# A 77-row matmul operand pair padded to 128 rows, with the steps of four engines rearranged

### What does this kernel compute?

```python
topv, topi = jax.lax.top_k(scores, K_TOP)            # 32 of 77, 4 heads
probs = jax.nn.softmax(topv, axis=-1)
attn_mean = attn.mean(axis=1)                        # tokens x 77
c_t = jnp.einsum('btg,bgd->btd', attn_mean, V)
c_t = c_t * text_mask[..., None]
x = layernorm(x_text, g_norm_in, b_norm_in)
scale_in, shift_in = jnp.split(c_t @ W_film_in + b_film_in, 2, axis=-1)
x = x * (1.0 + mod_gate * scale_in) + mod_gate * shift_in
y = s4d(x, log_dt, A_re, A_im, C_re, C_im, D_skip)   # FFT convolution
scale_out, shift_out = jnp.split(c_t @ W_film_out + b_film_out, 2, axis=-1)
y = y * (1.0 + mod_gate * scale_out) + mod_gate * shift_out
```

### What was edited?

AT and VW get 128 rows in place of 77. Two memsets in s_consts write zeros to rows 64 to 127 once, and the copies of ScalarE still write rows 0 to 76 of each batch, the first of them after the memsets. The film matmuls name the whole tiles, so they now run over 128 rows; a zero row adds nothing. The orders of all four engines are rearranged, the most in the first third (the openings are shown, later parts are cut).

```diff
--- before.py
+++ after.py
@@ ORDER, "pe", opening @@
-        center0/0 s_k0 var0/0 weigh0/0 s_pc0 s_m0 score0/0 center0/1 score1/0 weigh1/0 var0/1 s_vw score2/0 vw/0
-        s_w1 weigh2/0 score3/0 s_kern0 s_trig weigh3/0 s_ufly attnT/0 s_kern1 s_kern2 s_kern3 film_in/0 s_pexp
-        s_psin0 score0/1 weigh0/1 s_freq xt/0 score1/1 weigh1/1 dft/0 s_parg0 s_t1 s_qsin center0/2 s_wup mix/0
-        s_qarg weigh2/1 s_qexp score2/1 vw/1 weigh3/1 film_pre/0 top2/0 idft/0 score3/1 center1/0 var0/2 vw/2
-        center0/3 s_bup s_plag score0/2 film_out/0 var1/0 attnT/1 film_in/1 film_pre/1 xt/1 score1/2 dft/1 ffn_up0/0
...
+        s_k0 s_qsin center0/0 var0/0 s_pexp s_m0 s_trig center0/1 weigh2/1 score0/0 score1/0 s_vw score2/0 s_w1
+        var0/1 s_plag score3/0 attnT/0 vw/0 s_kern0 s_kern1 film_in/0 score0/1 center0/2 s_kern2 weigh3/1 s_kern3
+        score1/1 s_freq xt/0 dft/0 score2/1 s_t1 film_pre/0 score3/1 idft/0 s_wup var0/2 top2/0 center0/3 s_pc3 x1/2
+        s_bup vw/1 weigh1/2 s_psin2 center1/0 score0/2 var1/0 weigh1/1 film_out/0 attnT/1 film_in/1 film_pre/1
+        score1/2 xt/1 mix/0 dft/1 s_parg0 s_coef s_t2 ffn_up0/0 ffn_up1/0 score2/2 x1/0 s_qexp mix/2 s_masks
...
@@ ORDER, "act", opening @@
-        s_kgen0 s_qlag center0/0 var0/0 s_m0 center0/1 s_vw score0/0 var0/1 s_trig score1/0 s_plag score2/0 s_qexp
-        s_qsin s_psin0 s_psin1 s_cols score3/0 vw/0 s_pexp s_psin2 s_psin3 s_kern1 attnT/0 s_kern3 score0/1 s_freq
...
+        s_kgen0 s_qlag center0/0 var0/0 s_m0 s_pexp score0/0 s_trig center0/1 score1/0 s_plag s_vw score2/0 var0/1
+        s_qsin s_qexp score3/0 s_psin0 s_psin1 attnT/0 vw/0 s_kern1 s_psin2 s_psin3 s_cols s_kern3 score0/1 s_freq
...
@@ ORDER, "dve", opening @@
-        s_consts s_kgen0 s_masks s_k0 s_qarg var0/0 s_coef score0/0 score1/0 score2/0 s_w1 s_parg0 var0/1 score3/0
-        s_parg1 weigh3/0 s_qc s_pc0 s_pc1 s_pc2 s_pc3 s_cols s_kern1 s_kern3 film_in/0 score0/1 score1/1 mix/0
...
+        s_kgen0 s_k0 s_masks s_consts s_qarg var0/0 s_coef score0/0 score1/0 score2/0 s_w1 s_parg0 var0/1 score3/0
+        weigh3/0 s_qc s_pc0 s_pc1 s_parg1 s_pc2 s_pc3 s_cols s_kern1 s_kern3 film_in/0 score0/1 score1/1 mix/0
...
@@ ORDER, "pool" @@
-        weigh1/1 weigh2/1 weigh3/1 var0/2 s_dhigh mix/1 s_dlow weigh0/2 weigh1/2 weigh2/2 s_v1 k1/0 weigh3/2 mix/2
-        var0/3 weigh0/3 weigh1/3 weigh2/3 weigh3/3 k1/1 mix/3 k1/2 k1/3
+        weigh1/1 weigh2/1 weigh3/1 s_dhigh s_dlow mix/1 weigh0/2 var0/2 weigh1/2 weigh2/2 weigh3/2 k1/0 k1/1 mix/2
+        weigh0/3 s_v1 weigh1/3 weigh2/3 weigh3/3 var0/3 mix/3 k1/2 k1/3
@@ storage @@
-        wvf, VW = sb("wvf", [DC, 4 * D]), sb("VW", [SK, 2, 4 * D])
+        wvf, VW = sb("wvf", [DC, 4 * D]), sb("VW", [P, 2, 4 * D])
...
-        ASUM, AT = sb("ASUM", [P, 2, NT, SK]), sb("AT", [SK, 2, S])
+        ASUM, AT = sb("ASUM", [P, 2, NT, SK]), sb("AT", [P, 2, S])
...
@@ -844,14 +843,18 @@
                     last.then_inc(s["exps_done"], 1)
                 elif step == "attnT":
                     act.wait_ge(s["attnT_ready"], b + 1)
+                    if b == 0:
+                        act.wait_ge(s["pads_ready"], 1)
                     if b >= 2:
                         act.wait_ge(s["film_out_ready"], 2 * (b - 1))
-                    a(AT[:, b % 2, :], bank("attnT", b)[0:SK, :], ACT.Copy).then_inc(s["attnT_copied"], 1)
+                    a(AT[0:SK, b % 2, :], bank("attnT", b)[0:SK, :], ACT.Copy).then_inc(s["attnT_copied"], 1)
                 elif step == "vw":
                     act.wait_ge(s["vw_ready"], b + 1)
+                    if b == 0:
+                        act.wait_ge(s["pads_ready"], 1)
                     if b >= 2:
                         act.wait_ge(s["film_out_ready"], 2 * (b - 1))
-                    a(VW[:, b % 2, :], bank("vw", b)[0:SK, :], ACT.Copy).then_inc(s["vw_copied"], 1)
+                    a(VW[0:SK, b % 2, :], bank("vw", b)[0:SK, :], ACT.Copy).then_inc(s["vw_copied"], 1)
                 elif step == "xt":
                     act.wait_ge(s["xt_ready"], b + 1)
                     if b == 0:
@@ -1233,6 +1236,8 @@
                     nc.vector.memset(cst[:, 0:1], EPS)
                     nc.vector.memset(cst[:, 1:2], EPS * EPS / (1.0 + EPS))
                     nc.vector.memset(cst[:, 2:3], 1.0).then_inc(s["consts_ready"], 1)
+                    nc.vector.memset(VW[64:P, :, :], 0.0)
+                    nc.vector.memset(AT[64:P, :, :], 0.0).then_inc(s["pads_ready"], 1)
                 elif step == "s_masks":
                     linked(nc.vector.memset(maskrow[:, :, :], 0.0))
                     linked(nc.vector.memset(ones_bf[:, :], 1.0))
```

More of the change, by code:

```diff
@@ L100 @@
[L100 to L114, removed]
@@ L115 @@
-        mixA1/3 mixA2/3 var5/2 moe_out/1 wo/3 logits/2 center5/3 var5/3 units0/2 mix/3 s_psin3 expand/2 units1/2
-        spread0/2 spread1/2 logits/3 moe_out/2 units0/3 expand/3 units1/3 spread0/3 normA/3 spread1/3 s_udense
-        moe_out/3
+        s_k0 s_qsin center0/0 var0/0 s_pexp s_m0 s_trig center0/1 weigh2/1 score0/0 score1/0 s_vw score2/0 s_w1
+        var0/1 s_plag score3/0 attnT/0 vw/0 s_kern0 s_kern1 film_in/0 score0/1 center0/2 s_kern2 weigh3/1 s_kern3
+        score1/1 s_freq xt/0 dft/0 score2/1 s_t1 film_pre/0 score3/1 idft/0 s_wup var0/2 top2/0 center0/3 s_pc3 x1/2
@@ new lines @@
+        s_bup vw/1 weigh1/2 s_psin2 center1/0 score0/2 var1/0 weigh1/1 film_out/0 attnT/1 film_in/1 film_pre/1
+        score1/2 xt/1 mix/0 dft/1 s_parg0 s_coef s_t2 ffn_up0/0 ffn_up1/0 score2/2 x1/0 s_qexp mix/2 s_masks
+        ffn_down/0 s_wdn s_qlag weigh3/0 weigh3/3 s_pc0 mix/1 var2/0 idft/1 k1/0 film_out/1 s_misc score3/2
+        center1/1 s_dlow vw/2 center3/0 var3/0 s_pc1 var1/1 vw/3 var0/3 fold_up0/0 ffn_up0/1 ffn_up1/1 score0/3
+        fold_up1/0 attnT/2 fold_down/0 film_in/2 score1/3 center4/0 ffn_down/1 weigh2/2 xt/2 var4/0 var2/1 dft/2
@@ new lines @@
+        center3/1 q/0 scoreA0/0 var3/1 k1/1 weigh0/2 score2/3 film_pre/2 fold_up0/1 fold_up1/1 idft/2 s_ufly
+        film_out/2 s_consts s_psin1 center2/0 fold_down/1 s_psin0 scoreA1/0 center1/2 center4/1 s_cols weigh2/0
+        scoreA2/0 var1/2 s_v1 scoreA3/0 var4/1 score3/3 ffn_up0/2 weigh1/0 ffn_up1/2 maxT/0 ffn_down/2 s_kgen0
+        keyA0/0 keyA1/0 weigh0/1 mixA0/0 mixA1/0 attnT/3 keyA2/0 film_in/3 var2/2 normA/0 xt/3 top2/2 mixA2/0 s_qarg
+        dft/3 wo/0 center3/2 x1/1 weigh0/3 q/1 k1/2 center5/0 normA/3 weigh1/3 top2/1 var3/2 film_pre/3 var5/0
@@ new lines @@
+        scoreA0/1 idft/3 scoreA1/1 fold_up0/2 film_out/3 scoreA2/1 fold_up1/2 center1/3 scoreA3/1 logits/0 units0/0
+        var1/3 maxT/1 s_pc2 keyA0/1 fold_down/2 ffn_up0/3 ffn_up1/3 s_qal units1/0 keyA1/1 ffn_down/3 weigh0/0
+        keyA2/1 center4/2 var2/3 mixA0/1 s_dhigh mixA1/1 normA/1 mixA2/1 s_udense center3/3 var4/2 k1/3 var3/3 wo/1
+        center2/1 expand/0 q/2 center5/1 fold_up0/3 scoreA0/2 fold_up1/3 scoreA1/2 var5/1 fold_down/3 scoreA2/2
+        spread0/0 weigh3/2 center2/3 spread1/0 center4/3 logits/1 var4/3 scoreA3/2 moe_out/0 units0/1 s_parg1 q/3
@@ L118 @@
+        units1/1 expand/1 scoreA0/3 maxT/2 scoreA1/3 keyA0/2 spread0/1 spread1/1 scoreA2/3 keyA1/2 scoreA3/3 mixA0/2
+        keyA2/2 weigh2/3 maxT/3 mixA1/2 x1/3 keyA0/3 mixA2/2 s_psin3 keyA1/3 mixA0/3 normA/2 wo/2 keyA2/3 center5/2
+        mixA1/3 center2/2 mixA2/3 var5/2 moe_out/1 wo/3 logits/2 center5/3 var5/3 units0/2 expand/2 units1/2
+        spread0/2 top2/3 s_qc spread1/2 mix/3 logits/3 units0/3 moe_out/2 expand/3 units1/3 spread0/3 s_dfly
+        spread1/3 moe_out/3
     """,
     "act": """
-        s_kgen0 s_qlag center0/0 var0/0 s_m0 center0/1 s_vw score0/0 var0/1 s_trig score1/0 s_plag score2/0 s_qexp
@@ L131 @@
-        units1/1 maxT/2 expand/1 keyA0/2 keyA1/2 keyA2/2 maxT/3 keyA0/3 normA/2 keyA1/3 keyA2/3 center5/2 normA/3
-        var5/2 center5/3 logits/2 top2/2 var5/3 units0/2 expand/2 units1/2 logits/3 top2/3 units0/3 expand/3
-        units1/3
+        s_kgen0 s_qlag center0/0 var0/0 s_m0 s_pexp score0/0 s_trig center0/1 score1/0 s_plag s_vw score2/0 var0/1
+        s_qsin s_qexp score3/0 s_psin0 s_psin1 attnT/0 vw/0 s_kern1 s_psin2 s_psin3 s_cols s_kern3 score0/1 s_freq
+        xt/0 score1/1 dft/0 score2/1 center0/2 s_t1 film_pre/0 score3/1 var0/2 s_wup center1/0 center0/3 vw/1 var1/0
@@ new lines @@
+        attnT/1 score0/2 xt/1 film_pre/1 score1/2 dft/1 ffn_up0/0 s_t2 ffn_up1/0 center2/0 s_wdn var2/0 score2/2
+        k1/0 center1/1 vw/2 center3/0 score3/2 var3/0 vw/3 var1/1 var0/3 fold_up0/0 ffn_up0/1 ffn_up1/1 fold_up1/0
+        score0/3 attnT/2 center4/0 score1/3 center2/1 xt/2 var4/0 var2/1 dft/2 center3/1 q/0 var3/1 k1/1 score2/3
+        film_pre/2 fold_up0/1 fold_up1/1 center1/2 var1/2 center4/1 var4/1 ffn_up0/2 ffn_up1/2 score3/3 maxT/0
+        keyA0/0 keyA1/0 center2/2 attnT/3 keyA2/0 xt/3 var2/2 normA/0 dft/3 center3/2 q/1 k1/2 center5/0 var3/2
@@ new lines @@
+        var5/0 film_pre/3 fold_up0/2 fold_up1/2 center1/3 logits/0 units0/0 maxT/1 var1/3 keyA0/1 ffn_up0/3
```

(20 more changed lines are left out.)

### What did one profiled run look like?

The page is one execution under the profiler, slowest core; times in us unless marked ns, Lnnn a source line. Parts: engine busy times, 40 slices in busy tenths (PEclk is TensorE's granted clock), DMA queues, the critical chain, the costliest instruction groups (busy, mean ns, idle before and its releaser), DMA issues.

```text
span 372.1 us, 5311 instructions
## 1 busy us (share of the span) xinstructions
PE 300.9 (81%) x1518; PEld 152.2 (41%) x1518; DVE 273.7 (74%) x1214; ACT 217.8 (59%) x453; POOL 112.3 (30%) x174
## 2 busy tenths in 40 slices
PE   2770000599859799979979999999999999999995
PEld 1330000576527365735635543535442344622441
DVE  4999999999997589988999685486422268811553
ACT  4669999543422255496645378463786754665552
POOL 0388586562688316250054004050000000000000
PEclk9995555689966589999999999999999999999989
DMA  7940000000000000000000000000000000000001
GB/s 245 414 165 2 0 1 0 4 3 0 2 0 3 0 0 1 0 2 1 1 0 4 0 0 2 0 3 0 0 2 1 0 2 5 24 2 2 28 12 44
DMA packets 2624, 9.04 MB, mean 24 GB/s; under 512 B 547, under 2 KB 548, under 8 KB 2340
## 3 DMA queue, kind: packets, MB, share of 16 engines
q1 hardware_dynamic: 2596, 8.71, 6.2%
HBM read 7.66 MB, written 1.05 MB: 23 GB/s over the span
## 4 chain that ended last, share of the span: by engine, by line
PE 60%; DVE 31%; ACT 4%; issue 3%; DMA 1%; DVEq 0%
PE bank L457 59%; DVE R L1121 8%; DVE V L1114 6%; DVE MT L1024 5%; DVE arena L1024 4%; ACT arena L776 1%; DVE negm L1028 1%; DVE sel L1054 1%; DVE sm L1058 1%; DMA pack_kgen<-in_kgen 1%; DVE XG L1024 1%; DVE arena L1029 1%; DVE arena L1032 1%; ACT L773 1%; PE bank L538 1%
## 5 line engine op out<-in xcount | busy, mean ns | idle before, releaser
L776 ACT ACTIVATE arena<-bank 128x512 f32<-128x512 f32 (+3 forms) x75 | 38.5, 570 | 34.3 <-PE bank L457 23.2
L773 ACT ACT_TABLE_LOAD x27 | 34.6, 1283 | 28.6 <-PE bank L457 18.7
L457 PE MATMUL bank<-arena 128*32 128x16 f32 (+3 forms) x304 | 12.6, 226 | 41.6 <-DVE arena L1024 41.6
L1121 DVE MATCH_REPLACE8 R<-V,R 128x77 f32<-128x77 f32 x192 | 40.5, 221 | 0.0
L1087 DVE TENSOR_REDUCE pack_bfly<-bank 128x4 f32<-128x308 f32 x64 | 26.1, 468 | 8.9 <-PE bank L457 8.9
L1114 DVE MAX8 V<-R 128x8 f32<-128x77 f32 x192 | 31.2, 223 | 0.0
L457 PE MATMUL bank<-LO,pack_first 128*128 128x512 f32 x48 | 28.1, 678 | 3.1 <-ACT LO L776 2.8
L457 PE MATMUL bank<-arena,pack_dft 128*128 128x256 f32 (+1 forms) x96 | 29.5, 458 | 0.9 <-ACT arena L776 0.7
L457 PEld LDWEIGHTS bank<-arena 128*32 128x32 f32 (+1 forms) x304 | 10.4, 154 | 45.4 <-DVE arena L1024 42.0
L776 ACT ACTIVATE RS<-bank,cst 128x512 f32<-128x512 f32 x24 | 16.5, 688 | 20.3 <-PE bank L457 19.8
L1388 POOL TENSOR_TENSOR k0bd<-sel,w 128x308 f32<-128x308 f32 x16 | 13.3, 828 | 40.2 <-DVE w L1028 39.9
(11 more groups left out here) (200 smaller groups left out, 693.1 us busy)
## 6 DMA issues: line engine op xcount, KB each, us to landing
pack_bfly<-in_bfly SPq DMA_DIRECT2D x1, 2420.0 KB, 10.5
pack_dft<-in_dft SPq DMA_DIRECT2D x1, 1536.0 KB, 13.9
X<-in_x SPq DMA_DIRECT2D x4, 256.0 KB, 12.7
out_x<-X SPq DMA_DIRECT2D x4, 256.0 KB, 2.0
pack_ffn<-in_ffn SPq DMA_DIRECT2D x1, 512.0 KB, 14.7
pack_first<-in_first SPq DMA_DIRECT2D x1, 474.0 KB, 4.6
pack_moe<-in_moe SPq DMA_DIRECT2D x1, 452.0 KB, 15.5
pack_att<-in_att SPq DMA_DIRECT2D x1, 413.0 KB, 15.1
```

The source lines that it names most:

```text
L457: return nc.tensor.matmul(out, lhsT, rhs, start=start, stop=stop, **kw)
L773: nc.scalar.add_instruction(mybir.InstLoadActFuncSet(name=nc.get_next_instruction_name(), act_func_set_id=need, ins=[], outs=[]))
L776: return nc.scalar.activation(out, in_, func, **kw)
L1121: nc.vector.match_replace(R8[:, g % 2, r % 2, h, :], V8[:, g % 2, h, r, :], src, NEG)\
```

### What were the times without the change?

| | before |
|---|---|
| time, median of 3 runs | 374.71 us |
| the profiled execution's own time, and its span | 373.9 us, 372.1 us |
| busy: TensorE matmul, VectorE, ScalarE, GpSimd | 300.9, 273.7, 217.8, 112.3 us |
| chain that ended last | TensorE 60%, VectorE 31%, ScalarE 4% |
| mean granted clock of TensorE | 0.899 |

### Faster or slower?

New time over old: 1.0099, so slower.

The changed kernel takes 376.83 us (median of 11 runs, 375.31 to 378.43), the kernel before 373.92 us (11 runs on the same chip). The ratio is 1.0099, 95% interval 1.0073 to 1.0125: slower by about 2.9 us, nearly 1%. The ratios leave disturbed runs out, so they can differ a little from the quotient of two medians. The profiled execution has a span of 374.4 us, beside 372.1 of before.

A forecast was written before the change was run, and what follows sets the result against it. VectorE was taken to pace the kernel up to about 195 us, TensorE afterwards. Sum: 374.7 - 2.5 (clock) + 1.1 (memsets) - 0.5 (new order) = 372.8 us, range 366.5 to 378.5.

The forecast's parts named there:

- Padded film matmuls would bring the rise of the clock forward: Batch 1's eight film matmuls: counting all rows, they raise the clock at about 127 instead of 133 us, gaining 2 to 3 us.
- VectorE would run through the split kernel generation without idling: Kernel generation, film_in ahead of s_kern2: no idling on VectorE, 0 to minus 1 us, as much again for later batches' DVE steps.
- The memsets would cost 1.1 us: Ahead of the first normalization: two memsets add 1.9 us on VectorE, which had 0.74 us of slack, so plus 1.1 us.
- The strongest way to slower: ScalarE does s_pexp's exponentials before those of score0/0; VectorE's first selections wait up to 4 us, clock gain lost: 378 us.
- After 195 us the order hardly changes: After 195 us TensorE is busy 115.79 of the last 121 us at clock 0.99; any gain must come from before.

### Why was the prediction wrong?

The forecast was 372.8 us, a little faster; measured were 376.83 us and a ratio of 1.0099. The main cause: the new orders of ScalarE and VectorE cross each other in the set-up; undoing this alone took out 2.1 of the 2.9 us. VectorE prepares the second half of the sine arguments only after the first two products of the kernel generation, and ScalarE takes up these sines only after a copy that waits for GpSimd and TensorE, and after the copies of the first half. VectorE sits idle 3.69 us, where it had no wait over 0.2 us, TensorE then 4.83 us ahead of the first transform of the mixer's kernel, and that transform starts 7.4 us later. With ScalarE's two sine steps moved ahead of its copies for the kernel generation, and nothing else, the time went from 376.83 to 374.77 us, and from 1.0099 to 1.0012 (interval 0.9984 to 1.0039) of the kernel before. TensorE's wait ahead of that transform stayed (4.62 us), but the transform ran at a higher clock and ended 2.7 us earlier. With only this crossing put into the kernel before, it rose to 1.0080 (1.0043 to 1.0116); a small VectorE addition that took 3 us longer beside products of GpSimd may have a share in that. A second, smaller cost, which the traces show and no run took out, lies in the last third (the fifth point below).

Point by point:

- Padded film matmuls would bring the rise of the clock forward, worth 2 to 3 us. This step failed. The matmuls did run in 3.70 us instead of 7.20, but with the old 77 rows in the new orders they took 3.70 us too, and with the padding alone the kernel took 0.9993 of before (0.9953 to 1.0033). In a trace of the padding alone the clock rose at 125 us, ahead of the first of these padded matmuls at 126.51. The prediction took one slow stretch of the trace for a property of the operands. Whether the number of rows plays any part is left open. In the kernel before the eight 77-row matmuls ran at 0.50 for all of their 7.20 us; with the crossing put into it the clock fell from 1.00 to 0.50 within their first us (6.69 us in all); in the new orders they started at 1.00 and kept it. In none of the five padded traces do the eight start at 0.50. By the Trainium skill, "TensorE: Matmul & The Clock Gate", Part 1, the point at which the clock rises is "run-variable". The traces agree so far as the same two film_in products of batch 0, in the kernel before with the padding alone, took 3.37 us in one execution and 1.98 in the other.
- VectorE would run through the split kernel generation without idling, 0 to minus 1 us. This is the step that missed the cause. It read the rows of before, where VectorE indeed did not idle, as if they held for the new order. What it left out was the order of ScalarE, which the diff shows: in it the sines stand behind three steps that need TensorE. ScalarE waited 9.28 us for the first of them.
- The memsets would cost 1.1 us, 1.9 less 0.74 us of slack. The first normalization came 1.9 us late (17.97 against 16.05). The slack was used up as foreseen, but the work ahead of it had grown by 2.6 us: 2.1 by the memsets, 0.91 us each with gaps beside them, the rest by steps that the new order puts ahead and a long product that took 2.44 us instead of 2.29. Much of the delay goes in a later wait: with the memsets first, the start was 2.0 us earlier and VectorE only 0.4 us earlier at 61 us. What the memsets' place is worth in time the runs don't settle: the median fell by 0.6 us, the ratio from 1.0099 to 1.0028 (0.9994 to 1.0062).
- The strongest way to slower was named as the exponentials ahead of the first scores, at 378 us. The time came close to that, but not by this way: the first selection came at 27.38 instead of 25.63 us, 1.75 us late, which is less than the 1.9 us of the memsets.
- After 195 us the order hardly changes, so nothing was put down for it. This step failed too. From the last film products, those of batch 3, to the end three of the four traces with the old orders took 125.6 to 125.7 us (the fourth, a long execution, 127.5), the four with the new orders 127.3 to 129.0. The new lists put the transposed maxima of the second attention, batch 2, behind a step of the experts. ScalarE loads the table for its exponentials 2.24 us later (321.38 against 319.14), and the stretch around it takes TensorE 8.85 us instead of 7.29: 7.29 or 7.30 in all four traces with the old orders, 8.85 in all four with the new. The rest goes with the clock, which dips at another place in each trace (0.97 instead of 0.99 over the last third of the changed kernel). Some 1.6 us are an estimate from these traces; no run puts the step back alone.

Where the 7.4 us went before the end, the traces tell too. Of these, 3.7 are the idle time and 3.7 the preparation of the arguments that moved behind 61 us: VectorE should have been that much earlier at 61 us and wasn't, as it lost 1.6 us to the memsets and some 2 to GpSimd (below). When TensorE centers batch 2 for the FFN (156.19 against 154.30) 1.9 us were left, at the last film products (246.84 against 246.49) 0.35. The rest had been taken back in between by a clock of 0.95 instead of 0.87 at 107 to 195 us, and by waits of VectorE that were there before, which is busy 82.50 of these 88 us instead of 76.28. So the reordering also gave time back, and the crossing used it up: with the sine steps moved ahead, the trace reached the last film products at 245.31 us, 1.2 ahead of the kernel before, and then lost that and more in the last third.

### What carries over to other kernels?

When steps are reordered on several engines, follow each engine's producer in its own new list: a step that became late on one engine and one that was put behind a wait on another can cost together what neither list shows. No run here tried one of the two alone. Ask of every long row in a trace if it belongs to the operands or to when it ran, and look for the same shape elsewhere: in the kernel before eight 77-row film matmuls took 7.20 us in one place, while four of the same shape took 1.88 us in four others. A gain won in one stretch can hide a loss in another, so compare two traces at several points down to the end. A small operation beside another engine's large one can cost more than either list shows.

### What did the runs show of the hardware?

Some small operations of VectorE were held until a product of GpSimd ended. GpSimd has two large products at 47 to 55 us. In the kernel before one small VectorE step ran into the first, 3.12 us for what takes 0.15 elsewhere (negm, 128 x 4), and the selection just ahead of it (sel, 0.46 us) ended 0.2 us before GpSimd began. In the changed kernel both were caught, one under each product:

```profile
48.43 2.74 DVE L1057 SCALAR_TENSOR_TENSOR sel<-R,E 128x308 f32<-128x308 f32 x1
51.94 2.79 DVE L1031 TENSOR_SCALAR negm<-V 128x4 f32<-128x4 f32 x1
```
```profile
50.79 3.92 POOL L1393 TENSOR_TENSOR arena<-arena,AO 128x2048 f32<-128x2048 f32 x1
```

Both end as GpSimd's products end: negm at 54.73 and the second product at 54.71, sel at 51.17, about 0.3 us after the first, which is near the 0.46 us that sel takes undisturbed. MAX8 and MATCH_REPLACE8 go on at their usual 0.22 us a piece while GpSimd's products run. With the memsets first, sel started at 46.80, 0.07 us after GpSimd, and took 3.95 us: being earlier only made it wait longer. By the Trainium skill, "SBUF — State Buffer", "🔬 SBUF: two separate sides", some instructions of VectorE share a pair of ports with GpSimd as an exclusive lock, held for a full instruction. The ends that coincide agree with it. A hold of one instruction does not account for the one-row addition of 128 elements, which took 3.92 us beside four products of GpSimd in a row in three traces and 0.87 beside the same four in the kernel before; that stays open.
